# Constant matmuls between the groups of a four-layer graph network, node numbers in PSUM, and a ring of five groups in the fourth layer

## The chip, the cores and the metric

The kernel runs on one core of one Trainium2 chip. The metric is the device time of one execution in microseconds, as the median of several runs. The five engines named below are TensorE (PE, with its weight loads shown apart as PEld), VectorE (DVE), ScalarE (ACT), GpSimd (POOL) and SyncE (SP).

## What is computed

Four message-passing layers run one after the other over the same graph of 6250 nodes with 256 features and 100,000 edges, whose destinations are sorted. Each layer is wrapped in a residual sum and a layer norm.

```python
x = _layernorm(x + _L0_gnn_ref(x, edge_index, W, b))          # h = x W^T + b; segment_sum(h[dst], src)
x = _layernorm(x + _L1_gnn_ref(x, edge_index, W1, b1, ...))   # segment_sum(h[src], dst), 2-layer MLP, norm
x = _layernorm(x + _L2_gnn_ref(x, src, dst, edge_weight, ...))# segment_sum(w * x[dst], src), 2 batch norms
x = _layernorm(x + _L3_gnn_ref(x, edge_attr, edge_index, ...))# attention: softmax over each node's edges
# the fourth layer's core
e_ij = jnp.concatenate([h_i, h_j, edge_h], axis=-1) @ a_W + a_b
ex = jnp.exp(e_ij - seg_max[tgt])
alpha = ex / seg_sum[tgt]
out = jax.ops.segment_sum(alpha * h_j, tgt, num_segments=N)
```

## The kernel before

**Slots, groups, rounds.** The work of a layer is cut into slots of 128 edges. A slot belongs to one tile of 128 nodes (or a little of the next). Eight slots make a group (G=8), four groups a round (RG=4). Layers 0 to 2 have 784 slots, so 98 groups each, and layer 3 has 832 slots, 104 groups. For each slot POOL starts one indirect DMA (L633) that fetches 128 rows of 256 float32 from the layer's table in HBM into a ring of 32 slots in SBUF (four groups).

**Layers 0 to 2.** For each group DVE writes eight 128x128 selection matrices in one instruction (`select`, L1710: the node numbers `iota` compared with each edge's lane number). PE multiplies each matrix with the slot's 128 rows (`slot_sums`, L1154: 128x256 in float32, which the trace shows as two matmul records per slot; every second group also has a cross sum, L1149). The products go to PSUM banks 0 to 3, two slots to a bank. DVE adds each product to the accumulator ACC of its tile (`accumulate`, L1747, one add of 128x256 per slot; L1741 for the cross sum). The semaphore `summed` counts PE's sums; DVE waits on it before each second add, and POOL waits on it before it refills a ring slot. The semaphore `added` counts DVE's adds; before each second sum PE waits until the bank's old content is added, so PE may be up to four banks, that is one group, ahead of DVE. On DVE the order is: select of the next group, adds of this group, then a part of a job (norms and residuals of tiles that are complete). The jobs of layers 1 and 2 also have matmuls on PE (L1182, L1192, L1203). In layer 0 PE's loop is a hardware loop (`Fori`) from the third round on; in layers 1 and 2 it is written out.

**Layer 3.** For each group PE transposes the logits (`turn_logits`, L1306), DVE takes running maxima (L2022 to L2036), ACT takes exponentials (L897, L900), PE transposes them (`turn_probs`, L1312), ACT copies them to SBUF as the selection matrix (`copy_probs`, L906, 128x1024), PE makes the eight slot sums (`slot_sums_3`, L1164), and DVE folds them into the tile sums (`attend`, L2053). On PE the order for a group g is: `turn_probs(g+1)`, `slot_sums_3(g+1)`, `turn_logits(g+3)`. The ring has four groups there too, and POOL refills slot s-32 when its sum is counted. The loop `all_rounds_3` writes out four rounds, runs a hardware loop of one round, and writes out the last.

**PSUM.** Banks 0 to 3 hold the slot sums, bank 4 a job's transposes, bank 5 the job's first matmul, bank 6 layer 1's second one (`rows_pair`), bank 7 the cross sum.

The lines that the waits hang on, in `slot_sums` and in POOL's gather loop:

```python
for j in range(G):
    if j % 2 == 0:
        wait(pe, sem["added"], n + j - (G - 2))
    nc.tensor.matmul(slot_sum(j), sel[:, k % 2, j, :], ring[...], start=True, stop=True).then_inc(sem["summed"], 1)
...
if s >= R:
    used = s - R
    pool.wait_ge(sem["summed"], layer * SUMS + (used + 1 if layer == 3 else used + used // BIN + 2))
pool.indirect_dma_start(ring[:, s % R, 0:width], None, table[layer], ...).then_inc(gathered[s // G % RG], 16)
```

## Time and profile before

| what | value |
|---|---|
| runs: median (lowest to highest) | 6986.96 us (6966.94 to 7002.54) |
| profiled execution, its own time | 7003.1 us |
| span from first to last instruction | 7001.3 us |
| mean granted clock of TensorE | 0.723 of full speed |
| PE busy | 3704.0 us (53%) |
| DVE busy | 3575.6 us (51%) |
| POOL busy | 3941.7 us (56%) |
| ACT busy | 1412.4 us (20%) |

The span falls into five stages. Up to about 1683 us the first node rows, the edge features and the sorted lists are made; the change does not touch this. Then come layer 0 (1683 to 2853 us), layer 1 (2853 to 4098 us) and layer 2 (4098 to 5260 us), 240 us of batch norms and node rows, and layer 3 (5500 to 6985 us). No engine is busy for much more than half of the span, so the shares of busy time do not name a bound; the waits do. In the rows, the text after "idle before" and "<-" names what ended the idle time of an engine; "issue" means that the engine waited for nothing that the profile shows, and "remote" that the releasing event came later than the modelled end of the instruction that sent it.

### The profile page before, as it was taken

What the parts mean: (1) busy time and instruction counts of PE and PEld (TensorE: products, weight loads), DVE (VectorE), ACT (ScalarE), POOL (GpSimd) and SP (SyncE); (2) the same over time, 40 slices, a digit from 0 to 9 for tenths busy, and PEclk for the clock granted to TensorE, in tenths of its full rate; (3) what the DMA queues carried; (4) which work ended last, traced back from release to release, by engine and by line L of the source; (5) the groups of instructions that cost most, each with busy time, mean ns of one, the idle gap of its engine ahead of it and who ended that gap; (6) DMA issues with size and microseconds to landing.
All of it is one profiled execution on the core that took longest, in us unless ns stands there. A gap on an engine that the chain in (4) does not pass through costs nothing. (4 is left out here: it accounts for less than half of the span.)

```text
span 7001.3 us, 70285 instructions
## 1 busy us (share of the span) xinstructions
PE 3704.0 (53%) x13440; PEld 2686.7 (38%) x13440; DVE 3575.6 (51%) x11602; ACT 1412.4 (20%) x4446; POOL 3941.7 (56%) x4035
## 2 busy tenths in 40 slices
PE   5535445542555555454555545555556555555555
PEld 4323333331333333333444433444444444444444
DVE  8354453445444444455555544444445655555555
ACT  1000000000000000000000012222225345555555
POOL 1545546543676666666666646666660455555553
PEclk8767777765667776677777766777777777777777
DMA  3111111111333333233333322322220222222223
GB/s 101 40 30 41 38 35 41 41 33 46 95 96 95 97 96 95 85 93 89 94 92 93 90 69 89 91 91 90 90 83 23 88 78 80 76 78 78 78 78 62
DMA packets 257374, 520.92 MB, mean 74 GB/s; under 512 B 88217, under 2 KB 128621, under 8 KB 257139
## 3 DMA queue, kind: packets, MB, share of 16 engines
q0 software_dynamic: 179984, 423.92, 21.3%
q1 hardware_dynamic: 77155, 94.66, 4.6%
q14 instruction: 184, 1.51, 0.1%
q8 instruction: 51, 0.84, 0.1%
HBM read 483.72 MB, written 34.57 MB: 74 GB/s over the span
## 5 line engine op out<-in xcount | busy, mean ns | idle before, releaser
L633 POOL DMA_INDIRECT ZT<-table,meta_dst x1616 | 1570.1, 972 | 1319.5 <-PE ps L1164 490.6
L1154 PE MATMUL ps<-ZT,xT 128*128 128x256 f32 x4704 | 1637.0, 505 | 1106.6 <-DVE ACC L1747 740.0
L633 POOL DMA_INDIRECT ZT<-table,meta_src x1568 | 1568.7, 1000 | 816.8 <-issue 370.3
L1154 PEld LDWEIGHTS ps<-ZT,xT 128*128 128x128 f32 x4704 | 1138.2, 254 | 1600.5 <-issue 740.2
L1747 DVE TENSOR_TENSOR ACC<-ps,ACC 128x256 f32 x2352 | 998.8, 425 | 1276.6 <-issue 458.7
L594 POOL DMA_INDIRECT rec_src<-ZT x800 | 769.2, 961 | 726.5 <-DVE ZT L1669 496.6
L1164 PE MATMUL ps<-ZT,xT 128*128 128x256 f32 x1664 | 606.8, 541 | 526.5 <-ACT xT L906 378.2
L1164 PEld LDWEIGHTS ps<-ZT,xT 128*128 128x128 f32 x1664 | 458.9, 284 | 659.3 <-DVE X L2053 404.4
L1663 DVE SCALAR_TENSOR_TENSOR meta_src<-ps,bc 128x256 f32<-128x256 f32 x800 | 291.6, 421 | 689.2 <-remote 563.3
L1115 PE MATMUL ps<-bias,ones 128*128 128x256 bf16 x800 | 257.0, 321 | 640.0 <-DVE ZT L1669 474.8
L1116 PE MATMUL ps<-ewW,xT 128*128 128x256 f32 x1600 | 575.9, 462 | 0.0
L2053 DVE SCALAR_TENSOR_TENSOR X<-X,corr,ps 128x256 f32 x832 | 398.2, 479 | 256.6 <-PE ps L1164 138.1
L798 ACT ACTIVATE xT<-z,meta_src 128x128 f32<-128x128 f32 x784 | 239.5, 388 | 665.5 <-DVE z L1710 351.0
L696 ACT COPY xT<-ps 128x512 f32<-128x512 f32 x200 | 112.1, 587 | 1256.4 <-remote 766.6
L1115 PEld LDWEIGHTS ps<-bias,ones 128*128 128x128 bf16 x800 | 91.0, 114 | 688.9 <-issue 316.2
L1116 PEld LDWEIGHTS ps<-ewW,xT 128*128 128x128 f32 x1600 | 307.8, 239 | 106.1 <-issue 57.8
L725 ACT ACTIVATE ends<-ends 128x2 f32<-128x2 f32 (+1 forms) x100 | 20.6, 206 | 1408.5 <-DVE ends L1792 934.8
L1149 PE MATMUL ps<-ZT,sel_x 128*128 128x256 f32 x294 | 130.3, 534 | 324.0 <-issue 104.0
L900 ACT ACTIVATE ZT<-ps,bias 128x128 f32<-128x128 f32 x832 | 289.7, 370 | 1.5 <-issue 1.5
L886 ACT ACTIVATE ZT<-z,ev 128x128 f32<-128x128 f32 x832 | 255.0, 390 | 91.2 <-DVE z L2008 82.7
L906 ACT COPY xT<-ps 128x1024 f32<-128x1024 f32 x104 | 105.2, 1012 | 620.5 <-remote 562.7
L1149 PEld LDWEIGHTS ps<-ZT,sel_x 128*128 128x128 f32 x294 | 60.4, 243 | 366.6 <-issue 282.3
(412 smaller groups left out, 4331.8 us busy)
## 6 DMA issues: line engine op xcount, KB each, us to landing
ACC<-in_edge_attr SPq DMA_DIRECT2D x200, 240.0 KB
ZT<-table,meta_dst POOLq DMA_INDIRECT x1616
ZT<-table,meta_src POOLq DMA_INDIRECT x1568
rec_src<-ZT POOLq DMA_INDIRECT x800
table<-X SPq DMA_DIRECT2D x98, 128.0 KB
table<-ZT SPq DMA_DIRECT2D x49, 128.5 KB
table<-z SPq DMA_DIRECT2D x12, 512.0 KB
out<-X SPq DMA_DIRECT2D x48, 128.0 KB
```

The costliest lines, as they stand in the source:

```text
L594: pool.indirect_dma_start(rec_src, bass.IndirectOffsetOnAxis(ap=rec_of[0][:, c:c + 1], axis=0), pay_src[:, c, :], None).then_inc(scattered ...
L633: pool.indirect_dma_start(ring[:, s % R, 0:width], None, table[layer], bass.IndirectOffsetOnAxis(ap=ids[:, s, 0:1].bitcast(I32), axis=0)). ...
L798: nc.scalar.activation(sel[:, q, j, :], other[:, j, :], ACT.Copy, scale=meta_src[:, bass.ds(g * G + j, 1), 2:3].rearrange("p o f -> p (o f ...
L886: nc.scalar.activation(logit[:, j, :], other[:, j, :], ACT.Identity, scale=-BIG, bias=ev[:, j:j + 1]).then_inc(sem["mask_part"], 1)
L900: nc.scalar.activation(probT[:, j, :], att_bank(q)[:, j * P:(j + 1) * P], ACT.Exp, bias=bias[:, q, j:j + 1], accum_out=rsum[:, q, j:j + 1] ...
L1115: nc.tensor.matmul(o, ones16[:, :], bias16[:, 1, :], start=True, stop=False)
L1116: mm = nc.tensor.matmul(o, attrT[:, u % 4, j * P:(j + 1) * P], ewW[:, :], start=False, stop=True)
L1154: nc.tensor.matmul(slot_sum(j), sel[:, k % 2, j, :], ring[:, (2 + k) % RG * G + j, 0:D], start=True, stop=True).then_inc(sem["summed"], 1)
L1164: nc.tensor.matmul(slot_sum(j), sel[:, k % 2, j, :], ring[:, k * G + j, 0:D], start=True, stop=True).then_inc(sem["summed"], 1)
L1663: v.scalar_tensor_tensor(relu_out[:, q, j, :], z, 0.0, a_relu, ALU.max, ALU.mult, accum_out=zsum[:, q, 0, j:j + 1]).then_inc(sem["edge_par ...
L1747: v.tensor_tensor(dst, slot_sum(j), dst, ALU.add).then_inc(sem["added"], 1)
L2053: v.scalar_tensor_tensor(dst, dst, corr[:, q, j:j + 1], slot_sum(j), ALU.mult, ALU.add).then_inc(sem["added"], 1)
```

## The change

There are three parts.

1. **Constant matmuls.** `keep_warm(bank)` multiplies the identity with four copies of the identity side by side and writes the 128x512 float32 result to a whole sum bank; nobody reads it. In layers 0 to 2 `warm_until_next` puts four of them behind a group's sums, one for each of the banks 0 to 3, and each waits until both adds out of its bank are done. Layer 0 has them after all 98 groups (392 matmuls), layer 1 after all groups up to the second round and after two of four from then on (52 groups, 208), layer 2 after three of four (75 groups, 300). In layer 3 there is one ahead of each group's sums, behind `turn_probs`, and two behind `turn_logits`, all in bank 0 (103 groups, 309). That is 1209 in all.
2. **Node numbers in PSUM.** Once per layer 0 to 2 DVE copies `iota` to bank 7, and `select` reads it from there. The cross sum moves to bank 6, and layer 1's `rows_pair` writes to bank 5 (bank 6 for the last two jobs, which run after the sums). Since `columns_pair` writes bank 5 too, it now waits in layer 1 for `y_used` of the job before.
3. **Ring of five groups in layer 3.** 40 slots in place of 32, a fifth `gathered` semaphore, and a loop body of five rounds in place of one.

```diff
 GROUPS3 = SLOTS3 // G
+RG3 = 5
+R3 = G * RG3
 FRONT = P
 LIST = FRONT + T * FULL + P
...
@@ -164,11 +167,17 @@
 
 def all_rounds_3(eng, body):
 
-    for i in range(JOB_LAG + 1):
-        body(i)
-    with eng.Fori(JOB_LAG + 1, ITERS - 1) as i:
-        body(i)
-    body(ITERS - 1)
+    for i in range(RG3):
+        body(i, 0, i)
+    with eng.Fori(1, ITERS // RG3) as b:
+        for u in range(RG3):
+            body(b * RG3 + u, b, u)
+    body(ITERS - 1, ITERS // RG3, 0)
+
+
+def ring_group_3(b, u, k):
+
+    return b, u * RG + k
 
 
 def each_batch(body):
...
@@ -244,11 +253,13 @@
 
         o = T * HW - R * HW
         ring = ZT[:, o:].rearrange("p (s w) -> p s w", w=HW)
+        o = T * HW - R3 * HW
+        ring_3 = ZT[:, o:].rearrange("p (s w) -> p s w", w=HW)
         o = 0
         logit = ZT[:, o:o + G * P].rearrange("p (s e) -> p s e", e=P)
         o += G * P
         probT = ZT[:, o:o + G * P].rearrange("p (s e) -> p s e", e=P)
-        assert o + G * P <= T * HW - R * HW
+        assert o + G * P <= T * HW - R3 * HW
         sel = xT[:, :, :, :].rearrange("p q k n -> p q (k n)")[:, :, 0:G * P].rearrange("p b (s e) -> p b s e", e=P)
         other_out = z1[:, :].rearrange("p (q j d) -> p q j d", q=1, j=SB)
         other = z1[:, 0:G * P].rearrange("p (s e) -> p s e", e=P)
...
-        cross_sum = ps[:, 7, 0:D]
+        node_no = ps[:, 7, 0:P]
+        cross_sum = ps[:, 6, 0:D]
+
+        def y_pair(j, i):
+
+            bank = 6 if isinstance(j, int) and j >= NJ - 2 else 5
+            return ps[:, bank, i * D:(i + 1) * D]
 
         def slot_sum(j):
 
...
@@ -622,17 +648,19 @@
                 ids = meta[layer]
                 pool.wait_ge(sem["table_in"], TABLE_IN[layer])
                 wait(pool, sem["summed"], layer * SUMS)
+                rows, groups = (ring_3, RG3) if layer == 3 else (ring, RG)
+                depth = groups * G
                 for s in range(SLOTS3 if layer == 3 else SLOTS):
                     if layer < 2 and s % CH == 0:
                         pool.wait_ge(sem["listed"], layer * UC + s // CH + 1)
                     if layer == 3 and s == 0:
                         pool.wait_ge(sem["listed"], 3 * UC)
-                    if s >= R:
-                        used = s - R
+                    if s >= depth:
+                        used = s - depth
                         pool.wait_ge(sem["summed"], layer * SUMS + (used + 1 if layer == 3 else used + used // BIN + 2))
                     pool.indirect_dma_start(
-                        ring[:, s % R, 0:width], None, table[layer],
-                        bass.IndirectOffsetOnAxis(ap=ids[:, s, 0:1].bitcast(I32), axis=0)).then_inc(gathered[s // G % RG], 16)
+                        rows[:, s % depth, 0:width], None, table[layer],
+                        bass.IndirectOffsetOnAxis(ap=ids[:, s, 0:1].bitcast(I32), axis=0)).then_inc(gathered[s // G % groups], 16)
 
             pool.wait_ge(sem["fill_in"], FILL_IN)
             scatter_src(0, COLS)
...
@@ -1154,19 +1182,32 @@
                     nc.tensor.matmul(slot_sum(j), sel[:, k % 2, j, :], ring[:, (2 + k) % RG * G + j, 0:D],
                                      start=True, stop=True).then_inc(sem["summed"], 1)
 
-            def slot_sums_3(g, i, k):
-                wait(pe, gathered[k], i * (16 * G) + (3 * RING_USES[k] + 1) * 16 * G)
+            def slot_sums_3(g, q, b, e):
+                wait(pe, *ring_filled_3(b, e))
                 wait(pe, sem["sel_ready"], g + (3 * GROUPS + 1))
                 for j in range(G):
                     n = g * G + (3 * SUMS + j)
                     if j % 2 == 0:
                         wait(pe, sem["added"], n - G + min(2, G - j))
-                    nc.tensor.matmul(slot_sum(j), sel[:, k % 2, j, :], ring[:, k * G + j, 0:D],
+                    nc.tensor.matmul(slot_sum(j), sel[:, q, j, :], ring_3[:, ring_slots_3(e), 0:D][:, j, :],
                                      start=True, stop=True).then_inc(sem["summed"], 1)
+
+            def keep_warm(bank):
+
+                nc.tensor.matmul(ps[:, bank, :].rearrange("p (j e) -> p j e", e=P), ident[:, :],
+                                 ident[:, :].rearrange("p (o e) -> p o e", o=1).to_broadcast([P, 4, P]), start=True, stop=True)
+
+            def warm_until_next(layer, r, k):
+
+                n = sums_until(layer, r, k) + (1 if k % 2 == 0 else 0)
+                for bank in range(4):
+                    wait(pe, sem["added"], n + 2 * bank + 2)
+                    keep_warm(bank)
 
             def sums_round(r):
                 for k in quarters(r):
                     slot_sums(0, r, k)
+                    warm_until_next(0, r, k)
             for r in range(-1, 1):
                 sums_round(r)
             with pe.Fori(1, ROUNDS) as r:
@@ -1187,6 +1228,8 @@
                 n = in_job(j) * P
                 pe.wait_ge(sem["xT_sbuf"], XS[layer] + j + 1)
                 wait(pe, sem["z_sbuf"], 2 * (ZB[layer] + j))
+                if layer == 1:
+                    wait(pe, sem["y_used"], YB[1] + min(j, NJ - 2))
                 for m in range(KC):
                     for k in range(KC):
                         mm = nc.tensor.matmul(ps[:, 5, m * D:m * D + n], W[:, k, m * P:(m + 1) * P],
@@ -1195,9 +1238,10 @@
 
             def rows_pair(j):
                 pe.wait_ge(sem["z_sbuf"], 2 * (ZB[1] + j + 1))
-                pe.wait_ge(sem["y_used"], YB[1] + j)
+                if j >= NJ - 1:
+                    pe.wait_ge(sem["y_used"], YB[1] + j)
                 for i in range(in_job(j)):
-                    o = ps[:, 6, i * D:(i + 1) * D]
+                    o = y_pair(j, i)
                     nc.tensor.matmul(o, ones16[:, :], bias16[:, 0, :], start=True, stop=False)
                     for k in range(KC):
                         mm = nc.tensor.matmul(o, job_z[:, k * D + i * P:k * D + (i + 1) * P], W[:, KC + k, :], start=False,
@@ -1217,6 +1261,8 @@
                         columns_pair(1, j)
                     if j >= 0 and k == 3:
                         rows_pair(j)
+                    if j < 0 or k < 2:
+                        warm_until_next(1, r, k)
             turn_pair(1, NJ - 2)
             columns_pair(1, NJ - 2)
             turn_pair(1, NJ - 1)
@@ -1234,6 +1280,8 @@
                         turn_pair(2, j)
                     if j >= 0 and k == 2:
                         columns_pair(2, j)
+                    if j < 0 or k != 2:
+                        warm_until_next(2, r, k)
             for j in (NJ - 2, NJ - 1):
                 turn_pair(2, j)
                 columns_pair(2, j)
...
@@ -1315,21 +1363,25 @@
             turn_logits(0, 0)
             turn_logits(1, 1)
             turn_probs(0, 0)
-            slot_sums_3(0, 0, 0)
+            slot_sums_3(0, 0, 0, 0)
             turn_logits(2, 0)
 
-            def attend_round(i, last=False):
+            def attend_round(i, b, u):
+                last = isinstance(i, int) and i == ITERS - 1
                 for k in range(RG):
                     g = i * RG + k
                     if not last or k + 1 < RG:
                         turn_probs(g + 1, (k + 1) % 2)
-                        slot_sums_3(g + 1, *((i, k + 1) if k + 1 < RG else (i + 1, 0)))
+                        wait(pe, sem["added"], g * G + (3 * SUMS + 2))
+                        keep_warm(0)
+                        slot_sums_3(g + 1, (k + 1) % 2, *ring_group_3(b, u, k + 1))
                     if not last or k + 3 < RG:
                         turn_logits(g + 3, (k + 1) % 2)
-            attend_round(0)
-            with pe.Fori(1, ITERS - 1) as i:
-                attend_round(i)
-            attend_round(ITERS - 1, last=True)
+                    if not last or k + 1 < RG:
+                        wait(pe, sem["added"], (g + 1) * G + (3 * SUMS + 2))
+                        keep_warm(0)
+                        keep_warm(0)
+            all_rounds_3(pe, attend_round)
 
 
         @block.vector
@@ -1707,7 +1759,7 @@
                 else:
                     wait(dve, sem["summed"], sums_until(layer, r, k - 1))
                 into, done = (other, "one_ready") if layer == 2 else (sel[:, k % 2, :, :], "sel_ready")
-                v.tensor_tensor(into, iota[:, :].rearrange("p (o e) -> p o e", o=1).to_broadcast([P, G, P]),
+                v.tensor_tensor(into, node_no.rearrange("p (o e) -> p o e", o=1).to_broadcast([P, G, P]),
                                 m[:, bass.ds(g * G, G), 1:2].to_broadcast([P, G, P]), ALU.is_equal).then_inc(sem[done], 1)
                 if k % 2 == 0:
                     b = bin_of(r, k)
@@ -1760,6 +1812,7 @@
                         during[k](r - 1)
 
             def aggregate_all(layer, during):
+                link(v.tensor_copy(node_no, iota[:, :]))
                 select(layer, -1, 2)
                 all_rounds(dve, lambda r: aggregate(layer, r, during))
                 dve.wait_ge(sem["added"], (layer + 1) * SUMS)
@@ -1832,7 +1885,7 @@
                 mine = [place(acc3, j, i) for i in range(len(rows))]
                 dve.wait_ge(sem["y_psum"], j + (YB[1] + 1))
                 for i, x in enumerate(rows):
-                    ins = v.tensor_tensor(mine[i], ps[:, 6, i * D:(i + 1) * D], x, ALU.add)
+                    ins = v.tensor_tensor(mine[i], y_pair(j, i), x, ALU.add)
                 ins.then_inc(sem["y_used"], 1)
                 dve.wait_ge(sem["y_used"], j + (YB[1] + 1))
                 row_stats(1, step1a, j, job_norms(1), mine)
...
```

On PE, layer 0, from the end of the second group to the start of the third. L1154 before is L1182 after (the slot sums), L1149 is L1177 (the cross sum), L1197 is the constant matmul; `gathered2` says that the group's rows are there, `cross_ready` and `sel_ready` that its selection matrices are. Before:

```order
L1154 MATMUL ps<-ZT,xT 128x256 [waits added]
L1154 MATMUL ps<-ZT,xT 128x256
L1149 MATMUL ps<-ZT,sel_x 128x256 [waits cross_ready,added,sel_ready,gathered2]
L1154 MATMUL ps<-ZT,xT 128x256 [waits added]
L1154 MATMUL ps<-ZT,xT 128x256
```

After:

```order
L1182 MATMUL ps<-ZT,xT 128x256 [waits added]
L1182 MATMUL ps<-ZT,xT 128x256
L1197 MATMUL ps<-ident 128x512 [waits added] x4
L1177 MATMUL ps<-ZT,sel_x 128x256 [waits cross_ready,added,sel_ready,gathered2]
L1182 MATMUL ps<-ZT,xT 128x256 [waits added]
L1182 MATMUL ps<-ZT,xT 128x256
```

Four constant matmuls moved in between, each with a wait on `added`, so that the next group's first sum stands behind the last add of this group.

On PE, layer 3, in the hardware loop, from `turn_logits` (L1306) over `turn_probs` (L1312) to the next group's sums (L1164); the register rows belong to the waits. Before:

```order
L1306 MATMUL ps<-ident,ZT 128x128 x7
L85 REGISTER_ALU
L1312 MATMUL ps<-ident,ZT 128x128 [waits probT_ready]
L1312 MATMUL ps<-ident,ZT 128x128 x7
L85 ISA
L85 REGISTER_ALU [waits gathered0]
L85 REGISTER_ALU [waits sel_ready]
L1164 MATMUL ps<-ZT,xT 128x256 [waits added]
```

After (L1354, L1360, L1192 in the same roles, L1197 the constant matmul):

```order
L1354 MATMUL ps<-ident,ZT 128x128 x7
L88 REGISTER_ALU
L1197 MATMUL ps<-ident 128x512 [waits added]
L1197 MATMUL ps<-ident 128x512
L88 REGISTER_ALU
L1360 MATMUL ps<-ident,ZT 128x128 [waits probT_ready]
L1360 MATMUL ps<-ident,ZT 128x128 x7
L1197 MATMUL ps<-ident 128x512 [waits added]
L88 REGISTER_ALU
L88 REGISTER_ALU [waits gathered0]
L88 REGISTER_ALU [waits sel_ready]
L1192 MATMUL ps<-ZT,xT 128x256 [waits added]
```

The single constant matmul waits for the same adds that the first slot sum waited for already. The pair behind `turn_logits` waits for the first two adds of the group that was just summed, and `turn_probs` of the next group now stands behind it.

## Rows read from the trace of the kernel before

**Rows 1.** Windows, layers 0, 1, 2, 3: stretch, length, busy times, granted clock, DMA.
```profile
1683.00:2853.00 1170.00, 609.64 (x1682) 402.99 (x1682) 546.31 (x1270) 48.64 (x100) 798.52 (x793) 0.70 0.31 94
2853.00:4098.00 1245.00, 675.45 (x2209) 481.86 (x2209) 658.44 (x1565) 85.60 (x202) 778.28 (x785) 0.72 0.31 88
4098.00:5260.00 1162.00, 650.87 (x1942) 463.77 (x1942) 515.05 (x1070) 270.18 (x852) 784.91 (x793) 0.71 0.30 90
...
5500.00:6985.00 1485.00, 811.53 (x3321) 654.57 (x3320) 841.34 (x2886) 766.07 (x2855) 777.39 (x818) 0.74 0.29 77
```

**Rows 2.** Groups by line, POOL's gathers in layers 0, 1, 2, 3.
```profile
L633 POOL DMA_INDIRECT ZT<-table,meta_src x784 | 790.5, 1008 | 393.3 <-issue 184.2 <-PE ps L1154 82.6 <-remote 73.3
...
L633 POOL DMA_INDIRECT ZT<-table,meta_dst x784 | 778.6, 993 | 426.0 <-issue 185.1 <-PE ps L1154 141.2 <-remote 72.8
...
L633 POOL DMA_INDIRECT ZT<-table,meta_src x784 | 778.1, 992 | 423.4 <-issue 186.1 <-remote 92.2 <-PE ps L1154 71.9
...
L633 POOL DMA_INDIRECT ZT<-table,meta_dst x818 | 777.9, 951 | 670.9 <-PE ps L1164 490.6 <-issue 180.1 <-remote 0.3
```

**Rows 3.** Timeline, layer 0: gathers beside selects (start, length, engine, line).
```profile
1969.18 1.22 DVE L1710 TENSOR_TENSOR xT<-iota,meta_src 128x1024 f32<-128x1024 f32 x1
1969.42 1.81 POOL L633 DMA_INDIRECT ZT<-table,meta_src  x1 [0.30 <-PE ps L1154]
...
1971.53 0.94 POOL L633 DMA_INDIRECT ZT<-table,meta_src  x1 [0.30 <-issue]
```

**Rows 4.** Groups by line: DVE's adds in layers 0 to 2; PE's sums, layer 0; a reduction.
```profile
L1747 DVE TENSOR_TENSOR ACC<-ps,ACC 128x256 f32 x784 | 333.0, 425 | 452.9 <-issue 221.5 <-PE ps L1154 74.1 <-remote 73.7
...
L1747 DVE TENSOR_TENSOR ACC<-ps,ACC 128x256 f32 x784 | 332.9, 425 | 308.3 <-issue 90.5 <-PE ps L1154 68.9 <-remote 61.7
...
L1747 DVE TENSOR_TENSOR ACC<-ps,ACC 128x256 f32 x784 | 332.9, 425 | 515.5 <-remote 172.7 <-issue 146.7 <-PE ps L1154 76.5
...
L1154 PE MATMUL ps<-ZT,xT 128*128 128x256 f32 x1568 | 571.8, 520 | 458.8 <-DVE ACC L1747 292.1 <-issue 158.2 <-DMA ZT<-table,meta_src 4.0
...
L2023 DVE TENSOR_REDUCE att<-ps 128x8 f32<-128x1024 f32 x104 | 126.3, 1215 | 0.0
```

**Rows 5.** Timeline, layer 1: one group's sixteen matmul records, fast and slow clock.
```profile
3483.22 3.62 PE L1154 MATMUL ps<-ZT,xT 128*128 128x256 f32 x16
3519.07 6.74 PE L1154 MATMUL ps<-ZT,xT 128*128 128x256 f32 x16 [1.44 <-DVE ACC L1747]
```

**Rows 6.** Timeline, layer 0: DVE's adds when brisk, then when slow; window of the slow stretch.
```profile
1972.77 0.98 DVE L1747 TENSOR_TENSOR ACC<-ps,ACC 128x256 f32 x2 [0.21 <-DVE ACC L1747]
...
2037.43 0.42 DVE L1747 TENSOR_TENSOR ACC<-ps,ACC 128x256 f32 x1 [1.70 <-issue]
2040.96 0.42 DVE L1747 TENSOR_TENSOR ACC<-ps,ACC 128x256 f32 x1 [3.10 <-issue]
...
2030.00:2052.00 22.00, 7.97 (x17) 4.69 (x16) 3.73 (x10) 0.00 (x0) 16.18 (x18) 0.50 0.33 101
```

**Rows 7.** Timeline, layer 3: one turn of the loop between POOL, PE and ACT.
```profile
6312.34 1.04 PE L1312 MATMUL ps<-ident,ZT 128*128 128x128 f32 x8
...
6316.18 0.95 POOL L633 DMA_INDIRECT ZT<-table,meta_dst  x1 [0.30 <-issue]
...
6318.51 1.01 ACT L906 COPY xT<-ps 128x1024 f32<-128x1024 f32 x1 [6.89 <-remote]
...
6319.65 5.93 PE L1164 MATMUL ps<-ZT,xT 128*128 128x256 f32 x16 [6.27 <-ACT xT L906]
...
6321.14 0.94 POOL L633 DMA_INDIRECT ZT<-table,meta_dst  x1 [4.01 <-PE ps L1164]
...
6332.68 1.01 ACT L906 COPY xT<-ps 128x1024 f32<-128x1024 f32 x1 [4.92 <-remote]
```

**Rows 8.** Timeline, start of layer 3: copies of the probabilities of the second and third group.
```profile
5538.50 1.01 ACT L906 COPY xT<-ps 128x1024 f32<-128x1024 f32 x1 [7.24 <-remote]
...
5549.54 1.01 ACT L906 COPY xT<-ps 128x1024 f32<-128x1024 f32 x1 [4.50 <-remote]
```

More of the change, by code:

```diff
@@ L76 @@
 JOBS_INSIDE = ITERS - JOB_LAG
+assert RG3 > JOB_LAG and ITERS % RG3 == 1 and ITERS > 2 * RG3
 assert T % 2 and all((2 * j + 3) * BIN + 2 * j + 2 <= R * (j + JOB_LAG) for j in range(JOBS_INSIDE))
@@ L363, in gnn_program @@
         sem = {n: ctx.enter_context(nc.semaphore(n)) for n in names.split()}
-        gathered = [ctx.enter_context(nc.semaphore(f"gathered{i}")) for i in range(RG)]
+        gathered = [ctx.enter_context(nc.semaphore(f"gathered{i}")) for i in range(RG3)]
         scattered = [ctx.enter_context(nc.semaphore(f"scattered{i}")) for i in range(SG)]
@@ L1996, in _, with edge_values @@
             dve.wait_ge(sem["table_in"], TABLE_IN[3])
-            def edge_values(i, k):
+            def edge_values(i, k, b, e):
                 g = i * RG + k
-                dve.wait_ge(gathered[k], i * (16 * G) + (3 * RING_USES[k] + 1) * 16 * G)
+                dve.wait_ge(*ring_filled_3(b, e))
                 slots = bass.ds(i * R + k * G, G)
                 wait(dve, sem["mask_part"], g * G)
-                v.tensor_tensor(ev[:, :], ring[:, k * G:(k + 1) * G, D], value_3[:, slots],
+                v.tensor_tensor(ev[:, :], ring_3[:, ring_slots_3(e), D], value_3[:, slots],
                                 ALU.add).then_inc(sem["ev_ready"], 1)
@@ L2040, in after, with attend @@
                 return (i, k + n) if k + n < RG else (i + 1, k + n - RG)
-            def attend(i, k, last):
+            def attend(i, k, b, u, last):
                 g, q = i * RG + k, k % 2
@@ L2057, in attend @@
                     if j == 3 and (not last or k + 3 < RG):
-                        edge_values(*after(i, k, 3))
+                        edge_values(*after(i, k, 3), *ring_group_3(b, u, k + 3))
                 wait(dve, sem["run_done"], g)
@@ L2092, in attend_round @@
                 for k in range(RG):
-                    attend(i, k, last)
+                    attend(i, k, b, u, last)
                     if inside and k == 0:
@@ L2100, in _ @@
             for g in range(2):
-                edge_values(0, g)
+                edge_values(0, g, 0, g)
             for s in range(MAX_STEPS + 1):
                 maxima(0, 0, s)
-            edge_values(0, 2)
+            edge_values(0, 2, 0, 2)
             for s in range(MAX_STEPS + 1):
```

11 lines of the change are left out of this document (8 added, 3 removed).

## The prediction

> **What bounds the kernel now.** I read the windows by stage first [rows 1]. Layers 0 to 2 take 1170, 1245 and 1162 us and layer 3 takes 1485 us; in none of them is an engine busy for as much as 70% of the time, so a chain of waits sets the pace. The granted clock is 0.70 to 0.74, a mean of the half and the full level.
>
> Next come POOL's gathers by layer [rows 2], because POOL has the most to do in layers 0 to 2. With nothing in its way a gather takes 0.95 us and the next starts 0.30 us later [rows 2, 3], so 784 of them need 784 x 1.25 = 980 us, 10 us per group of eight. The layers take 1162 to 1245 us. The rest is two things. First, the mean gather is 1008, 993 and 992 ns there against 951 ns in layer 3, where there is no select. Second, POOL waits for ring slots, that is for PE's sums.
>
> Why are the sums late? PE hardly waits for data (4.0 us in layer 0) but 292.1 us for DVE's adds, and DVE waits 74.1 + 73.7 us for PE's sums in layer 0, 68.9 + 61.7 in layer 1, 172.7 + 76.5 in layer 2 [rows 4], 528 us in all. So the two wait for each other. Part of this is PE's clock: sixteen records of a group take 3.62 us at the full level and 6.74 us at the half level [rows 5]. Another part is DVE itself: in brisk stretches two adds and the gap ahead of them take 0.98 + 0.21 us, so 4 x 1.19 = 4.8 us per group, but in other stretches one add of 0.42 us follows the last after 2 to 3.5 us while POOL issues without a pause [rows 6]. There the clock is 0.50 and PE merely waits. The "issue" time ahead of the adds, 221.5 + 90.5 + 146.7 = 459 us [rows 4], is mostly this.
>
> Layer 3 is a closed loop [rows 7]. POOL's last gather of a group ends at 6317.13, the copy of the probabilities starts 1.38 us later, the sums 1.14 us after that, and the first sum frees a slot, so that POOL starts again at 6321.14. Eight gathers take 10 us, and the next copy starts at 6332.68: 14.17 us a group, which times 104 is nearly the stage. `turn_probs` had ended at 6313.38, yet its copy waited until POOL had stopped.
>
> **The change part by part.** The sum is made against the profiled execution's own 7003.1 us, which is 16 us above the median of the runs.
>
> *Node numbers in PSUM.* The gathers that meet a select take about twice as long, 1.81 against 0.94 us [rows 3]. Against the 951 ns of layer 3 the excess is 784 x (57 + 42 + 41 ns) = 110 us [rows 2]. The select reads 1024 values; a reduction that reads 1024 values from PSUM takes 1.215 us [rows 4], the select 1.22 [rows 3], so its own length should stay. POOL is not the only limit, since a POOL that is done earlier may only wait longer for its slots: I take two thirds, -75 us, between 0 and -110.
>
> The Trainium skill's page "SBUF — State Buffer", section "Who interferes with whom", says that a DVE instruction with two SBUF inputs contends with a GpSimd instruction that reads SBUF, and one with a single SBUF input does not. The doubled gather beside the select agrees [rows 3]; by the rule the whole 110 us of gather time go, and by the row alone I could not say that one input in PSUM is enough.
>
> *The clock in layers 0 to 2.* A clock of 0.70 to 0.72 means that about 58% of the time is at the half level. A slow group holds DVE 6.74 - 4.8 = 2.0 us longer than its adds need, a fast one not at all [rows 5, 6]. At most this is 294 groups x 0.58 x 2.0 = 340 us. Where DVE is slow by itself a faster PE is worth nothing; I put half of the slow groups there, and so take 170 us as the gain if the rest run at the full level.
>
> *The price of the waits.* No row has the constant matmul. It has 512 columns in float32, twice a slot sum, so by estimate 2 x 3.62/8 = 0.9 us fast and 2 x 6.74/8 = 1.7 us slow [rows 5]. Three of a group's four lie under the adds. The fourth waits for the group's last add, and behind it on PE stand the next group's sums, for which DVE waits: 0.9 + 0.9 + 0.2 = 2.0 us fast, 1.7 + 1.7 + 0.2 = 3.6 us slow, from the last add to the next. Until then DVE has the next select, 1.22 us, and its registers, about 1.5 us together, which hides most of it. Exposed are 0.5 us fast and 2.1 us slow in each of 98 + 52 + 75 = 225 groups: 110 us if all are fast, 470 if all are slow. In DVE's slow stretches it is hidden again, so I take half of the fast price and a little for groups that stay slow, +80 us. The lead of up to four banks that PE had is gone, and the 1.5 us are the only cover left. Clock and waits together: -170 + 80 = -90 us, between -340 and +320.
>
> The Trainium skill's page "TensorE: Matmul & The Clock Gate", section "A second HAM failure mode: psum-queue depth-cycling", describes a kernel in which short idle times between groups of matmuls make the clock swing between its two levels. Both lengths in [rows 5] agree with that here; by the rule filled gaps keep the full level and the waits cost the fast price.
>
> *Layer 3.* Its loop has no step that the change shortens: eight gathers, the release after POOL's stop, a copy of 1.01 us, one sum. A fifth group lets POOL start ten microseconds sooner once, and then it stops for a slot just as before. Nor is a step longer: `turn_probs` ended 3.75 us before POOL stopped [rows 7], and the pair ahead of it costs 1.8 us fast or 3.4 us slow, which fits; the single one lies under the copy. I take 0. If the pair is not covered in half the groups it is +50 x 2 = +100 us. In the other direction, the layer's second and third copies are only 11.04 us apart [rows 8]; were that kept for 85 groups, -265 us. I stay near the 14.17 us of [rows 7] because it is the steady state and [rows 8] the first three groups.
>
> *The rest.* The move of layer 1's rows to bank 5 puts a wait on the job before in front of `columns_pair`, about half a round after that job's adds; with it wait only the sums behind. The copies of `iota` are three in the program. I take 0 for both.
>
> Sum: 7003.1 - 75 - 90 + 0 = 6838 us, and on the scale of the median, 16 us lower, **6822 us**, 2.4% faster.
>
> **The rivals.**
>
> *Both loops open.* The sums come early enough that POOL in layers 0 to 2 never waits: 3 x 980 us plus some 50 us of start and end each is 3090 against 3577 us, -490; and the ring of five carries layer 3 at 11 us, -265. Together 6248 us by profile and 6232 by median; half of each gives 6610. For it: PE waits for no data, so the gathers are ahead. Against it: the slow stretches of DVE come with POOL's uninterrupted issue, which this would make more frequent. I call 6230 to 6670 this case.
>
> *The wait takes the place of the stall.* The clock stays near 0.7, as PE still stands idle for whole microseconds in the slow stretches of DVE. Then 225 groups pay 0.42 x 0.5 + 0.58 x 2.1 = 1.4 us, +320 us, or half of it where DVE is slow, +160; less 75 for the gathers this ends between +85 and +245, at 7072 to 7232 us by median: slower. It decides for itself if the granted clock in layers 0 to 2 stays under about 0.8. For it: PE's lead over DVE was the cover against late sums, and the change gives it up. Against it: gaps that are filled by 4 x 0.9 us leave PE little idle time in a 10 us group.
>
> *The clock rises and nothing follows.* The slow stretches of DVE, which no part touches, fill whatever POOL gains; layer 3 stays in its loop. Then the time is within 35 us of 6987. For it: 459 us of "issue" time [rows 4]. Against it: the 110 us of gathers are POOL's own.
>
> **How the numbers follow.** The forecast (6670 to 6950) has 0.45, both loops open 0.20, nothing follows 0.12, the wait in place of the stall 0.23. The predicted time is the forecast's own. The lower half of the open case and the upper half of the slow one are left out, about 0.10 each, which gives a range of 6480 to 7090 us. Faster by over 0.5% (about what a measurement of this kernel can tell from no change) is 0.45 + 0.20 = 0.65, within it 0.12, slower 0.23.
>
> **What would show it.** Gathers in layers 0 to 2 at a mean near 951 ns confirm the first term; the granted clock there above 0.85 confirms the second; DVE's adds waiting over 2 us for the first sum of a group show the price of the waits. In layer 3, copies 14.2 us apart show that the loop stands. A clock still near 0.7, or gathers still at 1.8 us beside a select, would make the prediction wrong, and so would layer 3 at 11 to 12 us a group, in the other direction.

## The result and the profile after

The changed kernel takes 7099.97 us (7087.68 to 7127.8, 10 runs) against 6987.04 us before (10 runs). The ratio is 1.0167, with a 95% interval of 1.0144 to 1.0190: 1.7% slower, where 2.4% faster was forecast and the range ended at 7090. The profiled execution of the changed kernel spans 7095.2 us, 94 us more than before.

The stages first. These are the windows of the four layers of the changed kernel, cut at its own stage ends; the columns are as in [rows 1].

```profile
1657.00:2908.00 1251.00, 885.46 (x2466) 516.63 (x2466) 543.79 (x1266) 48.62 (x100) 750.97 (x793) 0.81 0.29 88
2908.00:4170.00 1262.00, 819.45 (x2625) 524.72 (x2625) 658.06 (x1568) 85.02 (x200) 745.87 (x784) 0.80 0.30 87
4170.00:5373.00 1203.00, 841.19 (x2541) 509.83 (x2542) 513.68 (x1071) 271.22 (x853) 753.78 (x798) 0.81 0.29 88
5612.00:7079.00 1467.00, 999.51 (x3938) 692.62 (x3938) 839.07 (x2886) 766.37 (x2855) 779.41 (x817) 0.87 0.29 78
```

The granted clock rose from 0.70, 0.72, 0.71 and 0.74 to 0.81, 0.80, 0.81 and 0.87, which is what `keep_warm` was for. The time went the other way. For a sharper measure than windows I take the first and the last of a layer's 784 adds, from the view of that line, first of the kernel before, then of the changed one (duration min/median/max, then first and last start).

```profile
L1747 DVE TENSOR_TENSOR ACC<-ps,ACC x784: 411/425/426, 1698.3 to 2842.8; 128x256 f32 x196
L1747 DVE TENSOR_TENSOR ACC<-ps,ACC x784: 410/425/427, 2868.5 to 4069.0; 128x256 f32 x196
L1747 DVE TENSOR_TENSOR ACC<-ps,ACC x784: 417/425/427, 4113.1 to 5259.0; 128x256 f32 x196
```

```profile
L1799 DVE TENSOR_TENSOR ACC<-ps,ACC x784: 411/425/427, 1671.3 to 2898.1; 128x256 f32 x196
L1799 DVE TENSOR_TENSOR ACC<-ps,ACC x784: 417/425/427, 2922.6 to 4140.9; 128x256 f32 x196
L1799 DVE TENSOR_TENSOR ACC<-ps,ACC x784: 416/425/427, 4184.8 to 5372.2; 128x256 f32 x196
```

Layers 0 to 2 take 1144.5 + 1200.5 + 1145.9 = 3491 us before and 1226.8 + 1218.3 + 1187.4 = 3632 us after, 142 us more. Layer 3, from its first copy of the probabilities to its last, goes from 1449 to 1424 us. The first add comes 27 us sooner, in a stage that the change does not touch; in the profiles of all the kernels below it comes anywhere between 1655 and 1691 us. The stretch between layers 2 and 3 is 7 us longer, and 142 - 25 - 27 + 7 leaves 3 us to the 94 us of the spans.

Where do the 142 us show? Groups by line in layers 0, 1, 2 of the changed kernel, POOL's gathers and DVE's adds, to be held against [rows 2, 4]:

```profile
L661 POOL DMA_INDIRECT ZT<-table,meta_src x784 | 743.4, 948 | 507.3 <-PE ps L1182 189.1 <-issue 169.9 <-remote 98.8
...
L661 POOL DMA_INDIRECT ZT<-table,meta_dst x784 | 746.2, 952 | 489.3 <-PE ps L1182 212.4 <-issue 180.4 <-remote 54.7
...
L661 POOL DMA_INDIRECT ZT<-table,meta_src x784 | 744.3, 949 | 493.2 <-issue 181.3 <-PE ps L1182 148.5 <-remote 95.4
```

```profile
L1799 DVE TENSOR_TENSOR ACC<-ps,ACC 128x256 f32 x784 | 332.9, 425 | 566.1 <-remote 330.1 <-PE ps L1182 100.5 <-issue 64.9
...
L1799 DVE TENSOR_TENSOR ACC<-ps,ACC 128x256 f32 x784 | 333.0, 425 | 396.9 <-remote 156.7 <-PE ps L1182 96.4 <-issue 71.3
...
L1799 DVE TENSOR_TENSOR ACC<-ps,ACC 128x256 f32 x784 | 332.9, 425 | 566.0 <-remote 356.4 <-PE ps L1182 79.8 <-issue 57.6
```

The gathers fell from 1008, 993 and 992 ns to 948, 952 and 949 ns: 113 us of POOL's work are gone. But POOL's idle time rose from 1243 to 1490 us. On DVE the "issue" time ahead of the adds fell from 459 to 194 us, so the slow stretches of [rows 6] have nearly gone, and in their place the time that ends with "remote", an event of PE seen later than the modelled end of its instruction, rose from 308 to 843 us (119 such waits before, 234 after, 3.6 us in the mean).

One such wait, from the timeline of layer 0 after (PE, then DVE; start, length, engine, line):

```profile
1977.18 3.62 PE L1182 MATMUL ps<-ZT,xT 128*128 128x256 f32 x16
1981.03 3.49 PE L1197 MATMUL ps<-ident 128*128 128x512 f32 x6 [0.22 <-DVE ACC L1799]
1989.82 2.07 PE L1197 MATMUL ps<-ident 128*128 128x512 f32 x2 [5.30 <-issue]
```

```profile
1982.36 0.98 DVE L1799 TENSOR_TENSOR ACC<-ps,ACC 128x256 f32 x2 [0.20 <-issue]
1988.79 0.98 DVE L1799 TENSOR_TENSOR ACC<-ps,ACC 128x256 f32 x2 [5.45 <-remote]
```

PE had finished the group's last sum at 1980.80. DVE's last pair of adds starts at 1988.79, 8 us later, after 5.45 us in which it had nothing else to do. PE had three of its four constant matmuls in that time; the fourth waits for these adds, runs from 1989.82 at a granted clock of 0.50, and only then does the next group begin. In the kernel before nothing in the order on PE would have kept the next group's sums back. It is not always the last pair that is late: of the 843 us, 252 stand ahead of a group's last pair, 310 ahead of its third and 174 ahead of its second. In each case the fourth constant matmul, and with it the next group, comes later.

### The profile page after: what moved, and what is told of

It is laid out like the page before. It is cut to its first block and busy times, and to the rows that moved or that the text cites. A ratio compares the mean times of both kernels' runs of the same rounds, so it can differ in the third digit from the quotient of the medians.

```text
span 7095.2 us, 74823 instructions
## 1 busy us (share of the span) xinstructions
PE 4500.5 (63%) x15858; PEld 2925.0 (41%) x15858; DVE 3569.0 (50%) x11605; ACT 1413.5 (20%) x4446; POOL 3832.5 (54%) x4035
## 5 line engine op out<-in xcount | busy, mean ns | idle before, releaser
L661 POOL DMA_INDIRECT ZT<-table,meta_dst x1616 | 1540.4, 953 | 1353.9 <-PE ps L1192 467.1
L1197 PE MATMUL ps<-ident 128*128 128x512 f32 x2418 | 1496.1, 740 | 1011.5 <-DVE ACC L1799 745.5
L661 POOL DMA_INDIRECT ZT<-table,meta_src x1568 | 1487.7, 949 | 1000.4 <-issue 351.3
L1182 PE MATMUL ps<-ZT,xT 128*128 128x256 f32 x4704 | 1177.4, 403 | 116.6 <-DVE ACC L1799 95.5
L1197 PEld LDWEIGHTS ps<-ident 128*128 128x128 f32 x2418 | 481.9, 225 | 1689.2 <-DVE ACC L1799 1102.3
L1182 PEld LDWEIGHTS ps<-ZT,xT 128*128 128x128 f32 x4704 | 957.9, 205 | 352.7 <-DVE ACC L1799 115.0
L1192 PE MATMUL ps<-ZT,xT 128*128 128x256 f32 x1664 | 515.5, 475 | 330.7 <-ACT xT L934 196.3
L1192 PEld LDWEIGHTS ps<-ZT,xT 128*128 128x128 f32 x1664 | 393.0, 243 | 502.8 <-DVE X L2106 266.5
```

What stands on the lines that cost most here:

```text
L661: pool.indirect_dma_start(rows[:, s % depth, 0:width], None, table[layer], bass.IndirectOffsetOnAxis(ap=ids[:, s, 0:1].bitcast(I32), axis= ...
L1182: nc.tensor.matmul(slot_sum(j), sel[:, k % 2, j, :], ring[:, (2 + k) % RG * G + j, 0:D], start=True, stop=True).then_inc(sem["summed"], 1)
L1192: nc.tensor.matmul(slot_sum(j), sel[:, q, j, :], ring_3[:, ring_slots_3(e), 0:D][:, j, :], start=True, stop=True).then_inc(sem["summed"], 1)
L1197: nc.tensor.matmul(ps[:, bank, :].rearrange("p (j e) -> p j e", e=P), ident[:, :], ident[:, :].rearrange("p (o e) -> p o e", o=1).to_broad ...
```

## The experiments

The experiments ran on three chips: e1, e3, e5 and e7 on the first, where the kernel before took 7009 us, e2, e4, e6 and e8 to e12 on the second (6891 and 6895 us in two sets of runs), e13 to e16 on the third (6996 us). So times are compared as ratios to the runs of the kernel before in the same set, and layers between profiles of one chip; where a comparison goes across chips, the text says so.

### First: is it the constant matmuls, and what about them

e1_no_const: the changed kernel without any constant matmul.

```diff
-                    warm_until_next(0, r, k)
-                    if j < 0 or k < 2:
-                        warm_until_next(1, r, k)
-                    if j < 0 or k != 2:
-                        warm_until_next(2, r, k)
-                        wait(pe, sem["added"], g * G + (3 * SUMS + 2))
-                        keep_warm(0)
-                        wait(pe, sem["added"], (g + 1) * G + (3 * SUMS + 2))
-                        keep_warm(0)
-                        keep_warm(0)
```

> All 1209 constant matmuls and their waits are taken out; the node numbers in PSUM and the ring of five stay. Theory A (the constant matmuls do the harm, by whatever way): clearly faster than before, 6987 less most of the 110 us that gathers and selects cost each other, 6820 to 6920, and DVE's adds wait about 310 us in all on events that come later than the modelled end of the sums, as before, in place of 843. Theory B (the node numbers or the ring do the harm): it stays at 7050 to 7120.

Measured: 0.996 (0.9947 to 0.9974). The constant matmuls do the harm, but taking them out leaves almost no gain, 28 us where 67 to 167 were expected. DVE's adds still wait 393 us on "remote", where about 310 were expected. From the page of e1_no_const:

```profile
L661 POOL DMA_INDIRECT ZT<-table,meta_src x1568 | 1484.1, 947 | 906.8 <-issue 360.4
L1788 DVE TENSOR_TENSOR ACC<-ps,ACC 128x256 f32 x2352 | 999.2, 425 | 1344.8 <-issue 507.0
```

The gathers of layers 0 and 2 cost 1484 us in place of 1568.7 on the page of before, and POOL's idle time ahead of them rose by 90 us, from 816.8 to 906.8: what the gathers gained, POOL then stood idle.

e3_const_l012: only the removals of layer 3 from the diff above.

> The changed kernel without the 309 constant matmuls of layer 3; layers 0 to 2 as changed. Theory A with the harm all in layers 0 to 2: 7080 to 7130, layer 3 at 14.0 us a group. If the constant matmuls of layer 3 are what made that layer 25 us shorter, it is 20 to 30 us slower than the changed kernel; if the ring did, the same.

Measured: 1.0174 (1.0157 to 1.0191). All the harm is in layers 0 to 2: 3637 us from first to last adds against 3494 us in e1_no_const on the same chip, 143 us; the medians of the runs, 7124 and 6981 us, say the same.

e5_short: e3_const_l012 with 128 columns.

```diff
-                nc.tensor.matmul(ps[:, bank, :].rearrange("p (j e) -> p j e", e=P), ident[:, :],
-                                 ident[:, :].rearrange("p (o e) -> p o e", o=1).to_broadcast([P, 4, P]), start=True, stop=True)
+                nc.tensor.matmul(ps[:, bank, 0:P], ident[:, :], ident[:, :], start=True, stop=True)
```

> As e3_const_l012, but each constant matmul of layers 0 to 2 has 128 columns in place of 512: as many instructions and waits, a quarter of the time. Theory A2 (the time of the constant matmul behind the last add is what is lost): 0.7 us less in each of 225 groups, 120 to 160 us faster than e3_const_l012.

e7_halves: e3_const_l012 with each constant matmul as two of 256 columns.

```diff
+                for h in range(2):
+                    nc.tensor.matmul(ps[:, bank, h * D:(h + 1) * D].rearrange("p (j e) -> p j e", e=P), ident[:, :],
+                                     ident[:, :].rearrange("p (o e) -> p o e", o=1).to_broadcast([P, 2, P]), start=True, stop=True)
```

> As e3_const_l012, but each constant matmul of layers 0 to 2 is cut in two of 256 columns: the same time and the same waits, twice the records (16 more in a group of 50). Theory A1: 16 records at 4.5 per us are 3.5 us in each of 225 groups that have them, some of it hidden: slower than e3_const_l012 by 300 to 700 us. Theory A2: the same within 30 us.

Measured: 1.0057 (1.0041 to 1.0074) for the short ones and 1.0145 (1.0128 to 1.0162) for the halves. Theory A1, a queue of records that drains at a fixed rate, falls: twice the records cost nothing. The time of the constant matmuls counts, but less than A2 said (120 to 160 us): by the medians 74 us lie between 512 and 128 columns, and 69 of the 143 us are left with the short ones (by the profiles of layers 0 to 2 it is 57 and 87, but e5_short's profiled execution took 7066 us, 16 more than its median).

### Second: the waits, the lead, or PE's time

e4_waits_only: the changed kernel without constant matmuls, with the waits of layers 0 to 2.

```diff
                 for bank in range(4):
                     wait(pe, sem["added"], n + 2 * bank + 2)
-                    keep_warm(bank)
```

> The changed kernel without any constant matmul, but with the waits of layers 0 to 2 left in: PE starts a group only when the last add of the one before is done. Theory W (the lost lead of PE over DVE is the harm): slower than e1_no_const (0.996 of before) by 1 to 2%, 1.006 to 1.018 of before. Theory M (PE's own time in the constant matmuls is the harm): 0.99 to 1.00 of before, as e1_no_const.

e8_lead_kept: e3_const_l012 with all four in bank 0.

```diff
-                for bank in range(4):
-                    wait(pe, sem["added"], n + 2 * bank + 2)
-                    keep_warm(bank)
+                wait(pe, sem["added"], n + 2)
+                for _ in range(4):
+                    keep_warm(0)
```

> As e3_const_l012, with the same number of constant matmuls of the same size in layers 0 to 2, but all four go to bank 0 behind its two adds, so that PE waits for the first two adds of a group and no longer for its last ones: the lead of three banks stays. Theory W: as fast as e1_no_const or, if the faster clock is worth something, faster: 0.96 to 0.997 of before. Theory M: as e3_const_l012, 1.012 to 1.02.

e6_l0_no_wait: in layer 0 alone, `keep_warm(5)` four times and no wait.

> Constant matmuls in layer 0 alone, four behind each group, into bank 5, which layer 0 does not use, with no wait at all; layers 1 to 3 as in e1_no_const. Theory W: layer 0 (1164 us from first to last add in e1_no_const) stays or falls, 1080 to 1170, at a granted clock over 0.8. Theory M: 1190 to 1230 as in e3_const_l012.

e2_const_l3: the constant matmuls of layer 3 alone.

> Constant matmuls in layer 3 alone. If they do something there, layer 3 is 8 to 15 us shorter than in e1_no_const (1432 us between its first and last copy); if its loop does not depend on PE's clock, the same within 5 us and 0.994 to 0.998 of before.

Measured: 1.0093 (1.0069 to 1.0117) for the waits alone, 1.006 (1.0038 to 1.0083) with the lead kept, 1.0025 (1.0011 to 1.004) without waits in layer 0, and 1.002 (1.0002 to 1.0037) with layer 3's alone. The ratio of e8_lead_kept lies between what the two theories expected. Theory W's range leaned on e1_no_const's 0.996 from the first chip; on this one, e2_const_l3, which has no constant matmul in layers 0 to 2, is the base, at 1.002. Windows of layers 0 to 2, e8_lead_kept and then e2_const_l3, columns as above:

```profile
1661.00:2808.00 1147.00, 847.13 (x2444) 502.36 (x2443) 528.79 (x1183) 45.58 (x93) 738.53 (x781) 0.83 0.32 95
2832.00:4026.00 1194.00, 778.67 (x2583) 504.95 (x2581) 631.82 (x1484) 77.21 (x179) 732.60 (x773) 0.80 0.32 90
4069.00:5207.00 1138.00, 833.33 (x2536) 516.38 (x2535) 510.97 (x1066) 265.81 (x837) 737.35 (x780) 0.84 0.31 91
```

```profile
1660.00:2804.00 1144.00, 613.30 (x1661) 405.44 (x1660) 529.65 (x1183) 45.58 (x93) 740.04 (x781) 0.70 0.32 95
2828.00:4016.00 1188.00, 688.12 (x2167) 488.78 (x2165) 633.15 (x1484) 77.25 (x179) 735.77 (x773) 0.72 0.32 91
4059.00:5198.00 1139.00, 641.40 (x1938) 455.44 (x1936) 513.48 (x1067) 267.34 (x837) 740.36 (x781) 0.72 0.31 91
```

The same 900 constant matmuls, with 516 us more of PE busy in these windows and a clock of 0.80 to 0.84 in place of 0.70 to 0.72, change the three lengths by 3, 6 and -1 us. But e8_lead_kept's profiled execution took 6900 us, 21 less than its median, and by the medians (6921 and 6899 us) it is 22 us slower than the base. So the faster clock brought no gain that these runs show, and PE's extra time costs 8 to 22 us, far from 143, as long as PE may run ahead. The waits alone cost 59 us in the same layers (3528 us from first to last adds against 3469), and layer 0 without waits has 1149 us against 1143, at a clock of 0.85.

### Third: the other two parts, and what sets the pace

e9_port_only: the kernel before with `node_no` (and the moves of banks that belong to it).

> The kernel before with the node numbers in PSUM alone. Theory P (the pace of layers 0 to 2 is the chain between PE and DVE, and the 110 us that gathers lost beside selects come back as POOL's waits for slots): gathers at 947 to 953 ns in layers 0 to 2, POOL's waits up by 80 to 130 us, the time within 0.4% of before. The rival, that the gathers set the pace: 1.0 to 1.6% faster.

e10_ring_only: the kernel before with the ring of five.

> The kernel before with the ring of five groups in layer 3 alone. If layer 3 is the closed loop that the prediction saw, its median copy-to-copy time stays 14.0 to 14.2 us; the start may gain 10 to 20 us once: 0.995 to 0.999 of before. If the ring opens the loop, 12 us or less and over 1.5% faster.

Measured: 1.0026 (1.0014 to 1.0039) and 0.9994 (0.9977 to 1.0011). POOL's idle time in layer 0, with the node numbers alone, from the groups by line of e9_port_only:

```profile
L639 POOL DMA_INDIRECT ZT<-table,meta_src x784 | 742.1, 947 | 440.0 <-issue 185.7 <-PE ps L1160 126.1 <-remote 64.3
```

790.5 + 393.3 us have become 742.1 + 440.0 us: the sum is the same within 2 us, though the two profiles are of different sets of runs. In layer 3 the first and the last copy of the probabilities, of e9_port_only and of e10_ring_only (view of that line):

```profile
L912 ACT COPY xT<-ps x104: 1012/1012/1015, 5457.7 to 6866.9; 128x1024 f32<-128x1024 f32 x104
```

```profile
L932 ACT COPY xT<-ps x104: 1012/1012/1016, 5467.9 to 6856.7; 128x1024 f32<-128x1024 f32 x104
```

With the ring the layer takes 1389 us in place of 1409, 20 us less. The median step from copy to copy is 14.07 us in the first and 14.06 us in the second, so the loop of [rows 7] stands. In e2_const_l3, on the same chip, ring and constant matmuls together give 1397 us: the constant matmuls shorten this layer no further.

e11_l0_no_gather: e9_port_only with layer 0's gathers replaced.

```diff
+                    if layer == 0:
+                        nc.gpsimd.memset(ring[:, s % R, 0:width], 0.0).then_inc(filled, 1)
+                        continue
                     pool.indirect_dma_start(
```

> As e9_port_only, but in layer 0 POOL fetches nothing: in place of each gather it clears the 128x256 slot with a memset and counts it, so the sums are of zeros and the output is not the reference's. All sums, selects and adds remain. Theory P2 (POOL's issuing of gathers is what makes PE's sums arrive late at DVE and DVE slow): layer 0 falls from about 1145 us between first and last add to 650 to 800, and the slow adds vanish. The rival (PE and DVE pace themselves, whatever POOL does): over 1000 us.

e13_l0_const_no_gather: the same, with the change's constant matmuls and waits in layer 0.

> As e11_l0_no_gather (in layer 0 a memset in place of each gather, sums of zeros, an output that is not the reference's), with the change's four constant matmuls and waits in layer 0. Theory W1 (the waits cost because PE's sums arrive late at DVE while POOL issues gathers, and PE then has no other work): layer 0 stays at 740 to 800 us between first and last add, as without them (748). Theory W2 (PE's time behind the last add is lost in any case): 98 groups times 0.5 to 2.1 us, 800 to 950.

Each ran once, and each leaves out layer 0's data: its sums are of zeros. DVE's adds in layer 0 in the groups by line, first of e11_l0_no_gather, then of e13_l0_const_no_gather:

```profile
L1763 DVE TENSOR_TENSOR ACC<-ps,ACC 128x256 f32 x784 | 332.7, 424 | 156.3 <-PE ps L1167 38.0 <-DVE ACC L1763 29.5 <-PE ps L1162 23.6
```

```profile
L1776 DVE TENSOR_TENSOR ACC<-ps,ACC 128x256 f32 x784 | 333.1, 425 | 163.4 <-PE ps L1167 60.9 <-DVE ACC L1776 46.3 <-DVE ACC L1770 3.6
```

The first and last start of these adds, from the view of the line, in the same order, and the window of layer 0 of the second kernel:

```profile
L1763 DVE TENSOR_TENSOR ACC<-ps,ACC x784: 415/425/426, 1675.5 to 2423.8; 128x256 f32 x196
```

```profile
L1776 DVE TENSOR_TENSOR ACC<-ps,ACC x784: 415/425/427, 1656.5 to 2416.5; 128x256 f32 x196
```

```profile
1660.00:2460.00 800.00, 747.02 (x2483) 457.58 (x2481) 544.86 (x1246) 48.66 (x100) 265.70 (x779) 0.98 0.04 14
```

Without gathers layer 0 falls from 1150 us (e9_port_only, same chip) to 748 us. POOL alone would need 980 us for its gathers, so the two together take 170 us more than the slower of them alone. The clock is not the reason: it was 0.87 here, and in e8_lead_kept 0.83 with gathers did not shorten layer 0. DVE's idle time ahead of the adds falls to 156 us, and neither "remote" nor "issue" is left among its first three causes. With the constant matmuls and their waits it is 760 us, at a clock of 0.98: 12 us more, between two chips. Even at the fast price that the prediction gave, 0.5 us a group, 98 groups would lose 49 us. So the waits cost nothing that matters when PE's sums arrive on time, and the late sums under gathers are the likely reason for their cost. Two things are not apart here: the clock was full as well, and what is gone is both POOL's issuing and the transfers that it starts.

e16_one_last: e3_const_l012 with one constant matmul, behind the last add.

```diff
-                for bank in range(4):
-                    wait(pe, sem["added"], n + 2 * bank + 2)
-                    keep_warm(bank)
+                wait(pe, sem["added"], n + G)
+                keep_warm(3)
```

> As e3_const_l012 with one constant matmul in place of four: the last one, in bank 3 behind the last add. Theory L (what costs is what stands behind the last add): as e3_const_l012, 1.013 to 1.018. Theory T (all of PE's extra time costs): a quarter of the matmuls' share over the waits alone (1.0093), 1.009 to 1.012.

Measured: 1.0182 (1.0158 to 1.0205), the whole harm with a quarter of the matmuls; layers 0 to 2 take 3639 us from first to last adds, 3637 in e3_const_l012 on the first chip. What costs is the last one together with its wait, and theory T falls.

### Fourth: a shorter lead of POOL

e12_lead_24 (on e1_no_const), e14_ring_lead_24 and e15_ring_lead_16 (on e10_ring_only) let POOL run three, three and two groups ahead in layers 0 to 2.

```diff
-                    if s >= depth:
-                        used = s - depth
+                    ahead = depth if layer == 3 else 2 * G
+                    if s >= ahead:
+                        used = s - ahead
```

> As e1_no_const, but in layers 0 to 2 POOL may be three groups ahead of the sums and no longer four. Theory P2: POOL then pauses sooner and more often, DVE's slow stretches get shorter and the time stays within 1% of before, on either side. The rival (the gathers' lead is what keeps PE fed): 2% slower or more.

> The kernel before with the ring of five in layer 3, and POOL at most three groups ahead of the sums in layers 0 to 2. If the shorter lead is what made e12_lead_24 faster (0.9967, where the node numbers alone gave 1.0026), this is 0.992 to 0.996 of before; if it was the chance of one set of runs, 0.998 to 1.001.

> As e14_ring_lead_24 with POOL two groups ahead at most. If pauses of POOL are what helps, more of them help more: 0.98 to 0.993. If two groups no longer cover DVE's jobs, PE waits for data: 1.01 to 1.05.

Measured: 0.9967 (0.9947 to 0.9986), 0.9989 (0.9972 to 1.0006) and 0.9931 (0.991 to 0.9952). With three groups on the ring alone the gain of e12_lead_24 did not come again: 0.9989 is in the range that e14_ring_lead_24 gave to chance. With two groups the kernel is 0.7% faster than before, the fastest here with the right output. PE does wait longer for gathered rows: 606 us ahead of its slot sums, cross sums and their weight loads (which overlap), against 184 us in e14_ring_lead_24. Yet the kernel is 39 us faster than that one by the medians, and its layers 0 to 2 take 3446 us in place of 3506. POOL did not pause more: its idle time ahead of the gathers of layers 0 to 2 was 1274 us with three groups and 1220 with two. So the pauses that the expectation named are not shown, and why the shorter lead helps stays open.

## Why the prediction was wrong

Two gains that were forecast did not come, 75 + 170 us, and the waits cost 143 us where 80 were forecast. Together that is some 310 us; layer 3 and the 27 us at the start took a little of it back.

*What bounds layers 0 to 2.* "So the two wait for each other" was right, and e11_l0_no_gather shows more: the chain between PE and DVE takes 748 us when POOL gathers nothing. The reading left out why it does not go at that pace. The rows had it: 308 us of "remote" ahead of DVE's adds [rows 4], which the prediction added to DVE's waits for PE and put down to the clock and to DVE itself. ("PE hardly waits for data" counted the slot sums alone, 4.0 us in layer 0; the cross sums add 26 us there, which is still little.)

*Node numbers in PSUM, -75 us.* The gathers came to 948 to 952 ns, the forecast length. The Trainium skill's page "SBUF — State Buffer", section "Who interferes with whom", says that a DVE instruction with one SBUF input does not contend with GpSimd; the trace agrees. The step from 110 us of POOL's time to 75 us of the kernel's failed: POOL stands idle longer instead, and the term measured 0 or slightly worse (1.0026).

*The clock, -170 us.* This is the largest miss. The clock rose to 0.80 or more in layers 0 to 2, a little under the 0.85 named. Its worth was wrong: with the lead kept (e8_lead_kept) it brought no gain, 8 us more in the profiles' layers and 22 us more by the medians. The 2.0 us that a slow group was said to hold DVE longer do not reach the layer's length as long as PE may run ahead. PE still stood idle where DVE saw its sums late: behind the gap of 5.30 us above the clock was 0.50. The Trainium skill's page "TensorE: Matmul & The Clock Gate", section "A second HAM failure mode: psum-queue depth-cycling", from which the prediction took a full clock for filled gaps, describes such swings between the two levels for short idle times between groups of matmuls; the trace agrees. The clock was 0.80 to 0.84 with gathers and 0.98 without (e13_l0_const_no_gather).

*The price of the waits, +80 us.* Measured 143, and this is what made the kernel slower. The mechanism is the one described: PE's lead is gone and the last constant matmul stands behind the last add. The cover was wrong. "In DVE's slow stretches it is hidden again" held that a slow DVE hides PE; in fact DVE sees the sums late, by 8 us in the example above, and then the constant matmul and the next group's first sums follow in series. Of the 143 us, measured on the first chip, 59 are the wait itself (measured on the second) and the remaining 84 what stands behind it; e5_short has 74 us of this go with the columns.

*Layer 3, 0 us.* The loop stood at 13.8 us a group in the mean, 14.1 before. The ring gave 20 us, inside the bounds given; its constant matmuls show nothing beyond the spread between profiles.

*Rivals and range.* The rival "the wait takes the place of the stall" gave the sign and the size, +85 to +245 us; measured +113. But its price was that of a clock near 0.7, and it was to decide for itself if the clock stayed under about 0.8; it came about at 0.80 to 0.81. So that the size fits is in part luck. The clock was the wrong thing to go by: at 0.80 to 0.81 with the waits on the last adds 143 us were lost, at 0.80 to 0.84 without them 8 to 22. The range was also not what its own rule gives. It was to leave out the upper half of this rival, 7072 to 7232 us, which would put its end at 7152; it was set at 7090, 10 us short of the measured time.

## What to carry to other kernels

An engine's lead over its consumer is the cover for events that arrive late; do not give it up for a matmul that must wait for the consumer's last step, or put the filler where it waits for the first one, which here cost 8 to 22 us in place of 143. A faster clock, or a shorter transfer, is worth only as much as the wait that ends last depends on it: here both were had, and the engine that gained time waited longer. And when a trace shows events that are seen long after their instruction ended, find out what work has to stop for them to be punctual before putting a price on anything else.

## What was not expected of the hardware

- While POOL's gathers run, DVE sees PE's finished sums late (8 us in the example) and is itself slow (one add of 0.42 us after 2 to 3.5 us [rows 6]); without gathers the same 98 groups take 748 us in place of 1150. Which path on the chip the two share is not settled; a queue of PE's records that drains at a fixed rate is not it (e7_halves).
- The slow stretches of DVE and the late sums trade places: with the constant matmuls "issue" ahead of the adds fell by 265 us and "remote" rose by 535 us.
- The node numbers and the ring together gave 0.996 on one chip, and 1.0026 and 0.9994 apart on another, where both with layer 3's constant matmuls gave 1.002; the kernel before differs by 1.7% between these chips. Effects under half a per cent are not settled by one chip.
